# Halo-wide projections, a front tile in halves, and a first transfer in two pieces, in a fused state-space and expert block

**Profiler page.** One profiled execution on the slowest core, in us unless ns is written; L12 is line 12 of the kernel. 1 busy time (PEld: TensorE's weight loads), 2 busy tenths in 40 slices (PEclk: granted clock), 3 DMA queues, 4 the chain that ended last, 5 costly groups with the idle time before them and its releaser, 6 DMA issues.

```text
span 53.9 us, 936 instructions; the slowest of 8 cores (53.2 to 53.9 us)
## 1 busy us (share of the span) xinstructions
PE 49.2 (91%) x304; PEld 38.5 (72%) x304; DVE 37.2 (69%) x85; ACT 36.6 (68%) x63; POOL 27.8 (52%) x46
## 2 busy tenths in 40 slices
PE   4999999999999999999599999999999999998700
PEld 4994283323469999988499877788789979996600
DVE  0000469999859799967678778694999589947700
ACT  4400268989979999957689979719783847962510
POOL 6988970089100068899800099975935764500000
PEclk9999999999999999999999999999999999999999
DMA  0699899986100000000000000000000000000042
GB/s 0 197 273 173 164 253 292 292 249 242 59 0 0 12 0 0 0 0 6 0 6 0 0 0 0 0 0 6 0 0 0 12 0 0 0 0 0 0 121 74
DMA packets 1989, 3.27 MB, mean 61 GB/s; under 512 B 192, under 2 KB 1216, under 8 KB 1984
## 3 DMA queue, kind: packets, MB, share of 16 engines
q1 hardware_dynamic: 1984, 3.22, 21.9%
HBM read 2.95 MB, written 0.26 MB: 60 GB/s over the span
## 4 chain that ended last, share of the span: by engine, by line
PE 86%; DVE 4%; ACT 3%; issue 1%; ACTq 0%
PE psD L251 7%; PE psD L293 6%; PE psA L259 5%; PE psD L244 4%; PE psD L246 3%; PE psD L245 3%; PE psZ L246 3%; PE psZ L244 3%; PE psC L376 3%; PE psZ L245 3%; PE psZ L259 3%; PE psA L347 2%; PE psC L268 2%; PE psD L298 2%; PE psC L244 2%; PE psD L309 2%
## 5 line engine op out<-in xcount | busy, mean ns | idle before, releaser
L251 PE MATMUL psD<-const-float32-0.0 128*128 128x128 f32 x24 | 5.0, 377 | 0.8 <-PEq L1191 0.8
L251 PEld LDWEIGHTS psD<-const-float32-0.0 128*128 128x128 f32 x24 | 4.5, 284 | 0.7 <-issue 0.7
L962 DVE CAST pick_r<-pick 128x1024 fp32r<-128x1024 f32 x1 | 0.8, 756 | 6.1 <-POOL pick L1051 6.1
L554 ACT ACTIVATE conv<-psA,lead 128x512 f32<-128x512 f32 x2 | 1.5, 773 | 4.3 <-PE psA L259 4.3
L661 ACT ACTIVATE s_act<-psC,lead 128x512 f32<-128x512 f32 x4 | 2.8, 691 | 1.4 <-PE psC L246 1.1
L1108 POOL TENSOR_TENSOR w_l<-w_raw,w_h 128x768 fp32r<-128x768 f32 x2 | 3.6, 1812 | 0.0
L1119 POOL TENSOR_TENSOR h_l<-term,h_h 128x512 fp32r<-128x512 f32 x2 | 2.6, 1296 | 1.9 <-ACT h_h L668 1.9
L1072 POOL TENSOR_TENSOR decayed_z_c<-ae,sz_c 128x256 f32<-128x256 f32 x1 | 0.7, 732 | 5.3 <-ACT ae L587 5.3
L293 PE MATMUL psD<-xconv,wdt_sb 128*128 128x512 f32 x6 | 3.4, 644 | 0.0
L738 DVE SCALAR_TENSOR_TENSOR conv<-psA,lead,conv 128x511 f32<-128x511 f32 (+1 forms) x4 | 3.0, 747 | 0.5 <-ACT conv L554 0.4
L244 PE MATMUL psD<-x1h,w_h 128*128 128x512 f32 x8 | 3.2, 400 | 0.0
(11 more groups left out here) (249 smaller groups left out, 174.5 us busy)
## 6 DMA issues: line engine op xcount, KB each, us to landing
w_raw<-w_dram SPq DMA_DIRECT2D x3, 384.0 KB, 10.0
w_turned<-w_dram SPq DMA_DIRECT2D x1, 576.0 KB, 9.5
lead<-lead_dram SPq DMA_DIRECT2D x1, 352.0 KB, 2.8
lead<-lead_dram SPq DMA_DIRECT2D x1, 288.5 KB, 3.8
out_dram<-o_tm SPq DMA_DIRECT2D x2, 128.0 KB, 2.0
wdt_sb<-w_dt_dram SPq DMA_DIRECT2D x1, 224.0 KB, 5.8
wout_gate<-w_out_gate_dram SPq DMA_DIRECT2D x1, 132.0 KB, 5.8
wz_sb<-w_z_dram SPq DMA_DIRECT2D x1, 96.0 KB, 5.7
```

The lines of the kernel that those rows point to most:

```text
L251: pe.matmul(dst[:, 0:P], nothing, nothing, start=True, stop=True)
```

**Timings so far.**

| what | before |
|---|---|
| time, median of 3 runs (range) | 55.85 us (55.81 to 55.88) |
| time of the profiled execution | 55.63 us |
| its span, slowest core (all cores) | 53.9 us (53.2 to 53.9) |
| PE busy / DVE / ACT / POOL | 49.2 / 37.2 / 36.6 / 27.8 us |
| share of the chain that ended last, PE | 86% |
| first transfer issued / second issued | 0.74 / 1.17 us |
| chain on PE without another engine in it | 0.78 to 24.16 us |
| last matmul of the steps dt ends | 15.86 us |
| granted TensorE clock of the slowest core | 1.00 |

**Task.**

```python
xz = einsum('bld,ed->ble', x, W_in); x_inner, z = split(xz, 2)   # 128 -> 192 + 192
xc = depthwise_conv(x_inner, conv_w, width=3, padding=1) + conv_b
x_conv = silu(xc)
dt = softplus(x_conv @ dt_w.T + dt_b)
A_exp = exp(A * dt)
y = (cumsum(x_conv * dt * A_exp, axis=1) * A_exp + x_conv * Dp) * silu(z)
x = layernorm(x + y @ W_out.T)
x = layernorm(x + top2_of_8_experts(x) + shared_expert(x))
```

**Modification.** The front unit AF and the own unit AO are projected in two halves of 258 columns each (256 and a neighbour on both sides), and so are the halves of C. Both taps then read whole halves, and the halo matmuls and the operations that added edges are gone. The front's two halves are handed on one by one. C goes to two banks of psD, with 258 columns used of each. The z projection of channels 128 to 191 moves ahead of the own projection, with its weights at the end of the second input tensor. One filler matmul is dropped (8 to 7). The first transfer of 704 columns becomes one of 448 and one of 256. The copy of `pick` goes from VectorE to GpSimd, and the order of ScalarE's operations changes.

```diff
-    LEAD_2 = CR + T + 1
-    X_F, X_O = LEAD_1 - (T + 2), LEAD_1 + CR
-    IN_ZC, IN_ZA = slice(0, CR), slice(CR, CR + P)
+    WIDE = HALF + 2
+    LEAD_2 = CR + T + 2 + CR
+    X_F, X_O = LEAD_1 - (T + 2), LEAD_1 + CR + 1
+    FIRST = X_F + WIDE
...
-        psA = psum("psA", [P, 2 * T])
-        psC = psum("psC", [P, T])
+        psX = psum("psX", [P, 3, T])
...
+        psA, psC = psX[:, 0:2].rearrange("p n t -> p (n t)"), psX[:, 2]
...
-        ps_halo = psDC[:, 0:6]
+        ps_front, ps_own, ps_c_wide = (psC[:, 0:WIDE], psA[:, 0:WIDE]), psX[:, 1:3, 0:WIDE], psD[:, 1:3, 0:WIDE]
...
-            sp.dma_start(lead[:, 0:LEAD_1], lead_1).then_inc(lead_loaded[0], 16)
-            sp.dma_start(lead[:, LEAD_1:], lead_2[:, 0:LEAD_2]).then_inc(lead_loaded[1], 16)
-            sp.dma_start(wz_sb[:], w_z).then_inc(wz_loaded, 16)
+            sp.dma_start(lead[:, 0:FIRST], lead_1[:, 0:FIRST]).then_inc(lead_loaded[0], 16)
+            sp.dma_start(lead[:, FIRST:LEAD_1], lead_1[:, FIRST:]).then_inc(lead_loaded[1], 16)
+            sp.dma_start(lead[:, LEAD_1:], lead_2[:, 0:LEAD_2]).then_inc(lead_loaded[2], 16)
+            sp.dma_start(wz_a[:], w_z).then_inc(wz_loaded, 16)
...
-            def project_x():
-
-                pe.wait_ge(lead_loaded[0], 16)
-                project(psA[:, 0:T], win_a, x_front).then_inc(projected, 1)
-                pe.wait_ge(lead_loaded[1], 16)
-                for n, x in enumerate((x_front, x_own)):
+            def with_neighbours(first, r):
+
+                left = first - 1 + r * HALF
+                return lead[:, left:left + WIDE]
+
+            def project_front():
+                for r in range(2):
+                    pe.wait_ge(lead_loaded[r], 16)
+                    project(ps_front[r], win_a, with_neighbours(X_F + 1, r)).then_inc(projected, 1)
+
+            def project_c():
+                pe.wait_ge(lead_loaded[2], 16)
+                for n, first in enumerate((X_F + 1, X_O)):
                     for r in range(2):
-                        last = pe.matmul(psC[ROWS[r], HALVES[n]], win_c, x[:, HALVES[r]], start=(n == 0), stop=(n == 1))
+                        last = project(ps_c_wide[ROWS[r], n], win_c, with_neighbours(first, r))
                 last.then_inc(projected, 1)
-
-            def halo():
-
-                across = X_O - X_F - 1
-                lefts = (lead[:, X_F:X_F + T + 1:T], lead[:, X_F + HALF:X_F + HALF + across + 1:across])
-                rights = (lead[:, X_F + HALF + 1:X_F + HALF + across + 2:across],
-                          lead[:, X_F + T + 1:X_F + T + across + 2:across])
-                for at, x in ((slice(0, 2), lefts), (slice(2, 4), rights)):
-                    for r in range(2):
-                        pe.matmul(ps_halo[ROWS[r], at], win_c, x[r], start=True, stop=True)
-                pe.matmul(ps_halo[:, 4:6], win_a, lead[:, X_O:X_O + T + 1:T],
-                          start=True, stop=True).then_inc(halo_projected, 1)
+                for r in range(2):
+                    last = project(psZC[ROWS[r], 0:HALF], wz_c, x_own[:, HALVES[r]])
+                last.then_inc(z_projected, 1)
 
             def project_own():
-
-                project(psA[:, T:2 * T], win_a, x_own).then_inc(projected, 1)
+                pe.wait_ge(convolved, 2)
+                for r in range(2):
+                    last = project(ps_own[:, r], win_a, with_neighbours(X_O, r))
+                last.then_inc(projected, 1)
                 pe.wait_ge(wz_loaded, 16)
-                project(psZA, wz_sb[:, IN_ZA], x_own).then_inc(z_projected, 1)
-                for r in range(2):
-                    last = project(psZC[ROWS[r], 0:HALF], wz_sb[:, IN_ZC], x_own[:, HALVES[r]])
-                last.then_inc(z_projected, 1)
+                project(psZA, wz_a[:], x_own).then_inc(z_projected, 1)
...
                 step_from(psDF, DT_AA, AF, start=True)
                 pe.wait_ge(silu_done, 2)
+                step_from(psDC, DT_CC, C, start=True)
                 steps_from_c(0)
-                pe.wait_ge(edges_added, 2)
-                step_from(psDC, DT_CC, C, start=True)
...
-            keep_warm(psDF, 8)
-            project_x()
-            halo()
+            keep_warm(psDF, 7)
+            project_front()
+            project_c()
...
-            psum_in = (psA[:, 0:T], psC[:], psA[:, T:2 * T])
-            def middle_tap(u):
-                act.wait_ge(projected, u + 1)
-                act.activation(conv[:, u], psum_in[u], ACT.Identity, scale=const(u, W1),
-                               bias=const(u, CB)).then_inc(middle_done, 1)
-
-            def add_edge(u):
-                act.wait_ge(halo_projected, 1)
-                act.wait_ge(convolved, 1 if u == AF else 7)
-                at = 4 if u == AF else 5
-                act.activation(conv[:, u, T - 1:T], ps_halo[:, at:at + 1], ACT.Identity, scale=const(u, W2),
-                               bias=conv[:, u, T - 1:T]).then_inc(edges_added, 1)
-
-            convolved_at, edges_at = (2, 6, 8), (1, 0, 2)
+            def middle_tap(u, to, ps):
+                act.activation(to, ps, ACT.Identity, scale=const(u, W1), bias=const(u, CB)).then_inc(middle_done, 1)
+
+            def middle_front(r):
+                act.wait_ge(projected, r + 1)
+                middle_tap(AF, conv[:, AF, HALVES[r]], ps_front[r][:, 1:HALF + 1])
+
+            def middle_wide(u, ps):
+                act.wait_ge(projected, u + 2)
+                middle_tap(u, conv[:, u].rearrange("p (n t) -> p n t", n=2), ps[:, :, 1:HALF + 1])
 
             def silu_conv(u):
-                act.wait_ge(convolved, convolved_at[u])
-                if u != C:
-                    act.wait_ge(edges_added, edges_at[u])
+                act.wait_ge(convolved, (4, 6, 8)[u])
...
-            middle_tap(AF)
-            middle_tap(C)
-            add_edge(AF)
+            middle_front(0)
+            middle_front(1)
+            middle_wide(C, ps_c_wide)
             silu_conv(AF)
-            middle_tap(AO)
+            middle_wide(AO, ps_own)
+            silu_conv(C)
+            silu_z(1)
             silu_z(0)
-            silu_conv(C)
-            add_edge(AO)
-            silu_z(1)
             silu_conv(AO)
...
-            psum_A = psA[:]
-
-
-            def tap(u, at, src, w):
-
-                dve.scalar_tensor_tensor(out=conv[:, u, at], in0=src, scalar=const(u, w), in1=conv[:, u, at],
+            def tap(u, to, ps, w):
+
+                dve.scalar_tensor_tensor(out=to, in0=ps, scalar=const(u, w), in1=to,
                                          op0=ALU.mult, op1=ALU.add).then_inc(convolved, 1)
 
-            def taps_front():
-                dve.wait_ge(middle_done, 1)
-                tap(AF, slice(1, T), psum_A[:, 0:T - 1], W0)
-                dve.wait_ge(convolved, 1)
-                tap(AF, slice(0, T - 1), psum_A[:, 1:T], W2)
-
-            def taps_c():
-
-                by_half = conv[:, C].rearrange("p (n t) -> p n t", n=2)
-                ps = psC[:].rearrange("p (n t) -> p n t", n=2)
-
-                def tap_c(at, src, w):
-                    dve.scalar_tensor_tensor(out=by_half[:, :, at], in0=src, scalar=const(C, w), in1=by_half[:, :, at],
-                                             op0=ALU.mult, op1=ALU.add).then_inc(convolved, 1)
-
-                dve.wait_ge(middle_done, 2)
-                tap_c(slice(1, HALF), ps[:, :, 0:HALF - 1], W0)
-                dve.wait_ge(convolved, 3)
-                tap_c(slice(0, HALF - 1), ps[:, :, 1:HALF], W2)
-                dve.wait_ge(convolved, 4)
-                dve.wait_ge(edges_added, 1)
-                tap_c(slice(0, 1), ps_halo[:, 0:2].unsqueeze(2), W0)
-                tap_c(slice(HALF - 1, HALF), ps_halo[:, 2:4].unsqueeze(2), W2)
-
-            def taps_own():
-                dve.wait_ge(middle_done, 3)
-                tap(AO, slice(0, T), psum_A[:, T - 1:2 * T - 1], W0)
-                dve.wait_ge(convolved, 7)
-                tap(AO, slice(0, T - 1), psum_A[:, T + 1:2 * T], W2)
+            def taps_front(r):
+                to = conv[:, AF, HALVES[r]]
+                dve.wait_ge(middle_done, r + 1)
+                tap(AF, to, ps_front[r][:, 0:HALF], W0)
+                dve.wait_ge(convolved, 2 * r + 1)
+                tap(AF, to, ps_front[r][:, 2:WIDE], W2)
+
+            def taps_wide(u, ps):
+                to = conv[:, u].rearrange("p (n t) -> p n t", n=2)
+                dve.wait_ge(middle_done, u + 2)
+                tap(u, to, ps[:, :, 0:HALF], W0)
+                dve.wait_ge(convolved, 2 * u + 3)
+                tap(u, to, ps[:, :, 2:WIDE], W2)
...
-            dve.wait_ge(cleared, 3)
-            dve.tensor_copy(pick_r[:], pick[:]).then_inc(pick_built, 1)
             dve.wait_ge(lead_loaded[0], 16)
-            taps_front()
-            taps_c()
-            taps_own()
+            taps_front(0)
+            taps_front(1)
+            taps_wide(C, ps_c_wide)
+            taps_wide(AO, ps_own)
...
+            def copy_pick():
```

(44 more changed lines are left out.)

**Effect.** Slower: a run takes 2.8% more time than it did.

The change made the kernel slower: 57.26 us (median; 57.07 to 57.48) against 55.81 us, a ratio of 1.0276 with a 95% interval of 1.0238 to 1.0314. In some executions of these kernels two or more cores of a die have a mean granted clock near 0.84, and such executions are left out of every time and ratio here.

What follows compares the result with a forecast made beforehand. TensorE was taken to bound the kernel where the change acts, ahead of the steps dt. Filler 0.47 us plus halo 0.49 us less 0.03 us for extra columns gave 0.93 us gained: 54.95 us, range 54.6 to 55.5 us.

Steps and rivals of the forecast that it cites:

- one place later and a little larger: Second input's landing, ahead of C: from 5.0 us before to 5.4 us, while the halved front keeps TensorE busy until 5.8 us.
- The filler, 0.47 us: TensorE's start: sixteen filler records took 3.75 us, so dropping one filler, ending them at about 4.06 us, gains 0.47 us.
- The halo, 0.49 us: TensorE ahead of the steps dt: removing the halo matmuls, 0.18 + 0.31 us, shortens the kernel by 0.49 us.
- The other engines: Beside TensorE: nothing else takes the bound over; VectorE loses edge operations, own unit's silu begins at about 11.2 us, later stages only move.
- The sum: Whole kernel: 0.47 + 0.49 - 0.03 = 0.93 us gained, the 0.03 us being for two more columns to each 256.
- The moment of full rate: TensorE's early projections: it starts at half rate and speeds up at about 6.2 us as before; if later, part is lost.
- The way to the other side: Before the front: fillers end before data, TensorE idles 0.3 us, half rate through C and own unit; 57.1 us, slower 0.07.

**Why the prediction was wrong.**

**The main cause.** The kernel became slower because its second input, which the projection of unit C (channels 128 to 191) needs, landed late: TensorE stood idle for it and on some cores then ran at half clock. The prediction let the second input land at 5.4 us, ahead of TensorE's need at 5.8 us, from its new place and size alone. It landed at 6.2 to 7.4 us, and on the slowest core TensorE was done with the front (the tile ahead of C) at 5.3 us already. It idled for up to 2.17 us, and on three of eight cores the granted clock then fell from 1.00 to 0.50 (2.4 to 1.2 GHz) for some 3 us, so that the four projections that follow took 5.09 us and not 3.45 us. Splitting the first transfer is what moved the landing: put alone into the kernel before, it moved the second input from 5.2 to 6.65 us and cost 1.1% (56.25 us). With the changed kernel's first transfer whole again it landed at 5.5 us. With five matmuls of zeros in the wait the changed kernel kept its clock and took 56.14 instead of 57.26 us, so that 1.1 us of the loss is what TensorE lost in rate after the wait.

One end is open. With its first transfer whole again, the changed kernel still took 56.52 and 56.65 us: the other cores ended at 52.0 to 53.6 us, but in both executions one core ended at 54.7 or 54.9 us, in the traced one because TensorE ran at half rate until past 10 us with a granted clock of 1.00. So the split accounts for the landing and the wait, while the time isn't all given back when it is undone, and no run settles whether the new order of the projections has a part in that.

The step that failed was the estimate of that landing, "one place later and a little larger". I had added one issue, 0.48 us, and left out that a second transfer of some 100 KB costs more than its issue: a 32 KB piece in the same place moved the landing by 0.6 us, one of 128 KB by 1.4 us, and a whole 96 KB transfer by 1.8 us, each in the mean of the cores. The Trainium skill, "DMA: Bandwidth & Descriptors", section "Specifications", puts the smallest transfer that still runs at full rate at 512 bytes. The pieces here have rows of 1,792 and 1,024 bytes, above that, and yet the engines moved 146 GB/s between 3 and 5 us where they had moved 259, while the 32 KB piece, with rows of 256 bytes, delayed the landing least; no run isolates the row's length, but here the figure was no guard.

**The filler, 0.47 us.** The prediction counted one dropped matmul of zeros as 0.47 us gained. That term was mis-sized. One filler less in the kernel before gave a ratio of 0.9981 (0.9958 to 1.0004), 0.1 us and at most 0.2 us. The slowest core of the trace had its data at 3.5 us, but on the eight cores of that execution the first transfer landed between 3.5 and 4.3 us, and the time is that of whichever core is last. Also, TensorE didn't bound every core: on four of the eight the convolution's taps on the front tile began only at 6.76 us, behind VectorE's copy of `pick`, and the steps ended at 15.3 us, 0.6 us before the slowest, though TensorE had been early. A landing and a bound read on one core were taken for all.

**The halo, 0.49 us.** The prediction counted the halo, the small matmuls for the edges of the tiles, as 0.49 us gained. This term held. (They are five matmuls, ten as recorded, and not ten matmuls.) From C's start to the end of the steps dt the work takes 8.83 us after on a core at full rate and 9.62 us before; without the 0.18 us that C's half-rate beginning cost before, it is 0.6 us less. In the changed kernel with its first transfer whole, seven of eight cores ended at 52.0 to 53.0 us, against 53.2 to 53.9 us. That is more than TensorE's savings alone; the likely rest is that the copy of `pick` had left VectorE as well, which no run tested by itself.

**The other engines.** That nothing after the steps would take over the bound held: what the slowest core had lost by the end of the steps, 17.79 - 15.86 = 1.93 us, is about what its span had lost, 1.8 us.

**The sum.** 55.85 - 0.93 is 54.92 us; the 54.95 us of the forecast is a slip of 0.03 us without weight.

**The moment of full rate.** The assumption that TensorE speeds up at about 6.2 us on all cores doesn't hold. Before, it ran the front in 1.1 to 1.3 us on four cores and in 1.9 us or more on the four others. The Trainium skill, "TensorE: Matmul & The Clock Gate", section "What's actually happening", says that the throttled state is the default and that activity releases it. By that rule an idle stretch in the middle of the projections is a risk, and the trace agrees on three cores: full clock during the front, 0.50 after waits of 1.74 to 2.17 us. The way to the other side that the prediction named as the strongest, idle time and then half rate at 57.1 us, came close to the measured 57.26 us, but by luck: it had the idle time of 0.3 us ahead of the front, where the fillers are, and not 2.17 us between the front and C, where the split put it. The chance of 0.07 was too small for a change that moves the landing of data while it shortens the work ahead of it.

**What to carry to other kernels.**

A transfer split so that its first part comes sooner can delay the input queued behind it, here by 0.6 to 1.4 us: price the landing of the next input, on all cores and not on the slowest alone, before the gain of the first part. Early in this kernel an idle stretch of TensorE of 2.17 us cost itself and then 1.5 us more in lost clock on the slowest core, and with eight cores the worst one counts. Where a wait can't be removed, matmuls of zeros in it can pay (here 1.1 us for one line), but they too can overrun the landing: on one core the five held TensorE 1 us beyond it.

**What the runs showed of the hardware that was not expected.**

- The length of the wait alone doesn't decide whether the clock falls. In the changed kernel waits of 1.74 us and more lost it and those up to 1.38 us didn't; with the z weights (96 KB) put ahead of the second input in the kernel before, two cores waited 1.84 and 1.72 us and kept a mean clock of 0.979 and 0.992, while core 1 waited 2.17 us and ran at 0.50 until about 14 us.
- TensorE can run at half rate with a granted clock of 1.00 in the records: C in 1.92 us and not 1.09 us on one core of the changed kernel with a whole first transfer. Single cores as late as that, or later, appeared without a trace in 2 of 42 executions of the kernel before (55.5 and 56.2 us, mean clock 0.984 and 0.985) and in 2 of 12 with one filler less (57.0 and 57.1 us, mean clock 1.00). Why they appear was not settled.
- Transfers queued behind the second input don't wait for it. With the z weights ahead the engines had moved some 1,080 KB by 7.0 us, when it landed in the mean, though only 754 KB were queued up to and with it (22 + 227 + 247 + 244 + 120 + 219 GB/s over one microsecond each, the mean of the cores, against 352 + 96 + 288.5 KB of 1,024 bytes). Counted in the same way on each core up to its own landing, in KB of 1,000 bytes and over all queues, the engines moved 140 to 260 KB beyond what was queued in the kernel before, 225 to 430 KB in the changed kernel, and with the z weights ahead 140 KB on the two cores with an early landing but 340 to 500 KB on the six with a late one.
